# A transformer stack on one core: four token groups taken through two halves of the layers, with two pairs of layers put side by side in one stage

## The chip, the cores and the metric

The kernel runs on one core of a Trainium2 chip. The metric is the device time of one execution in microseconds (us), the median of several. The core has five engines with an instruction queue each: TensorE (PE, with its weight loads as PEld), ScalarE (ACT), VectorE (DVE), GpSimd (POOL) and SyncE (SP), which here issues the transfers.

## The reference

2048 tokens of width 128 pass four layers, each of them a macaron: half of a feed-forward layer, an attention-like layer, half of the same feed-forward layer again.

```python
x = x + 0.5 * L0_ffn(ln(x)); x = x + L0_attn(ln(x)); x = x + 0.5 * L0_ffn(ln(x))   # 16 experts; attention
x = x + 0.5 * L1_ffn(ln(x)); x = x + L1_attn(ln(x)); x = x + 0.5 * L1_ffn(ln(x))   # 8 experts; state-space scan
x = x + 0.5 * L2_ffn(ln(x)); x = x + L2_attn(ln(x)); x = x + 0.5 * L2_ffn(ln(x))   # binarised MLP; delta rule
x = x + 0.5 * L3_ffn(ln(x)); x = x + L3_attn(ln(x)); x = x + 0.5 * L3_ffn(ln(x))   # attention over a tile and experts; Mamba + attention

def L3_ffn(x):                       # x is cut into tiles of 128 tokens
    q, k, v = x @ Wq + bq, x @ Wk + bk, x @ Wv + bv
    x = x + softmax(q @ k.T * scale) @ v @ Wo + bo
    gates = softmax(x @ Wg + bg)
    hmid = relu(einsum('bsh,ehd->bsed', x, W1) + b1)          # 8 experts of width 512
    return x + einsum('bse,bseh->bsh', gates, einsum('bsed,edh->bseh', hmid, W2) + b2)

def L1_attn(x):                      # 16 states for each of 128 channels
    z, dt, C = x @ Wz, softplus(...), x @ WC ; u = silu(conv(x))
    for n in range(16):
        h_n[t] = exp(dt[t] * A_n) * h_n[t - 1] + drive_n[t]
        y[t] += C_n[t] * h_n[t]
    return ((y + D * u) * silu(z)) @ Wout
```

## The kernel before

Everything is in fp32 and in SBUF between the layers. A group is 512 tokens (`GT`), as four tiles of 128 (`T`) or two sequences of 256 (`NB`). Layer 0 is done first for all tokens. Then a hardware loop runs four times (`GROUPS`), and each round takes one group through 14 stages: `L1Ffn`, `L1Attn`, `L1Ffn`, `L2Ffn`, `L2Project`, `L2Delta`, `L2Mix`, `L2Ffn`, `L3Ffn`, `L3Mamba`, `L3Mlp`, `L3Attention`, `L3Mlp`, `L3Ffn`, and then `Stream.swap`, which copies the result to `x_out` and the next group from `x_next` to `x_res`. A stage is a class with one method for each engine; what stands in these methods is the order on the engine, written by hand. Between two stages stands a barrier, `Kit.end` (L111 to L121): all engines drain, SP clears the semaphores of the stage and sets them going again.

- `Norm` computes the layer norm; its `tensor` issues 24 bf16 matmuls with no use for the result (L311, `WARM`) ahead of the four transposes (L314).
- `Mlp` is a run of units. A unit multiplies a 128x128 block of first weights with `nT` (up, L353, 512 columns), ACT applies the function (L390 for the kind "plain"), and four 128x128 matmuls with the second weights follow (down, L366). TensorE issues up(u+1) ahead of down(u). After every `per` units DVE adds the sum to `x_res` (`take`, which is L532 for the experts).
- `L3Ffn` is norm, q, k, v (L695 to L700), scores (L705), softmax, transposes (L713), values and output (L720 to L727), router (L451, `Router`), and 32 plain units. `L1Ffn` has 16 gated units (two ups, L353 and L355).
- `L1Attn` has a head (projections, convolution, softplus in L252 to L260) and 16 steps. In a step ACT makes the decay and two scaled copies (L919, L924, L928), DVE the drive (L973), the scan (L983) and the product with C (L993), POOL a sum and a copy (L1012, L1015), TensorE the row of C (L888) and the sum over the steps (L892).
- `L2Mix` has sums over the four filtered inputs (L2566 to L2569), four hidden layers (L2511 and L2520, with gelu, L2552) and their logits (L2527), a softmax, the mixing (L2611, L2616), an rms norm and the output projection (L2532, L2536).

All stages share one scratch tensor `arena`, the eight PSUM banks, and for the weights of the experts one page `weights_page`: SP loads L3's weights into it during `L2Ffn` and L1's weights during the last `L3Ffn` of a round (`page_to_l3`, `page_to_l1`).

## Time and profile before

| | us |
|---|---|
| median of three runs (lowest, highest) | 3907.36 (3882.57, 3911.58) |
| the profiled execution, its time | 3893.32 |
| its span, first to last instruction | 3891.5 |
| mean granted TensorE clock, share of full | 0.835 |

The profile is of one execution on the one core. Its times are from the start of the span; the granted clock of a stretch is 1.00 where TensorE runs at 2.4 GHz and 0.50 where it runs at 1.2 GHz throughout. An engine's idle time before an instruction is given with what ended it.

### The profile page before, as it was taken

To read this page: it belongs to the slowest core of one execution; us is meant where nothing else is said; L and a number is where in the kernel's file an instruction comes from. 1 tells how busy PE (TensorE), PEld (TensorE's weight loads), DVE (VectorE), ACT (ScalarE), POOL (GpSimd) and SP (SyncE) were. 2 spreads that over 40 slices of the span, in tenths; PEclk is the share of its full clock that TensorE was granted. 3 is DMA by queue.
4 is the path that set the end of the run, shared out by engine and by line. 5 is a ranking of instruction groups with operands and counts; after the bars stand their busy time and mean duration, and the time that the engine had idled before them with its cause. 6 is when DMAs were issued, how large, how long until landed. Compare 5 with 4: busy or idle time off the path is not lost.

```text
span 3891.5 us, 53406 instructions
## 1 busy us (share of the span) xinstructions
PE 2887.8 (74%) x21072; PEld 1979.8 (51%) x21128; DVE 1760.5 (45%) x4611; ACT 1191.9 (31%) x2074; POOL 486.4 (12%) x484
## 2 busy tenths in 40 slices
PE   4565667386587976868878789598786886879768
PEld 3453444384255644634645456256554553556446
DVE  3525453533754154265533533744235247542442
ACT  2125453021431324333223233431223224313242
POOL 0261110061310001021100000301000003100000
PEclk9687889598797898988868889697798997868989
DMA  3240001150010000101000001010000010100001
GB/s 106 97 114 6 11 5 35 47 167 11 0 45 2 1 1 1 40 1 44 2 1 1 1 1 40 1 44 2 1 1 1 1 40 0 45 1 1 1 1 39
DMA packets 48604, 92.88 MB, mean 24 GB/s; under 512 B 4161, under 2 KB 36929, under 8 KB 46273
## 3 DMA queue, kind: packets, MB, share of 16 engines
q1 hardware_dynamic: 37104, 80.74, 5.8%
q0 software_dynamic: 11264, 8.92, 1.5%
q8 instruction: 158, 2.59, 0.3%
q14 instruction: 78, 0.63, 0.1%
HBM read 78.90 MB, written 12.32 MB: 23 GB/s over the span
## 4 chain that ended last, share of the span: by engine, by line
PE 56%; DVE 19%; ACT 8%; DMA 6%; issue 5%; POOL 3%; SPq 1%; POOLq 1%; DVEq 1%; ACTq 0%; another core or an unknown queue 0%
PE bank L366 10%; PE bank L353 10%; PE bank L311 3%; DMA between<-x_out 3%; PE bank L355 2%; DVE arena L983 2%; DMA between<-arena,route_index 2%; POOL between L1846 2%; PE bank L2106 1%; PE bank L314 1%; PE bank L2836 1%; ACT arena L919 1%; ACT arena L1317 1%; PE bank L1228 1%; PE bank L2800 1%
## 5 line engine op out<-in xcount | busy, mean ns | idle before, releaser
L366 PEld LDWEIGHTS bank<-weights_page,arena 128*128 128x128 f32 x3200 | 418.8, 192 | 202.7 <-issue 167.8
L366 PE MATMUL bank<-weights_page,arena 128*128 128x128 f32 x3200 | 425.1, 277 | 10.0 <-DVE arena L410 5.4
L353 PE MATMUL bank<-nT,weights_page 128*128 128x512 f32 x800 | 425.9, 617 | 0.0
L311 PE MATMUL bank<-ident_bf 128*128 128x256 bf16 x1440 | 243.3, 347 | 201.7 <-SPq L115 181.4
L302 POOL TENSOR_TENSOR arena<-arena,weights_sb 128x4 f32<-128x4 f32 x64 | 64.7, 1010 | 2413.1 <-DVE arena L288 1853.9
L311 PEld LDWEIGHTS bank<-ident_bf 128*128 128x128 bf16 x1440 | 173.9, 124 | 264.6 <-issue 212.8
L532 DVE SCALAR_TENSOR_TENSOR x_res<-bank,arena,x_res 128x128 f32<-128x128 f32 x512 | 143.6, 343 | 349.5 <-PE bank L366 349.5
L390 ACT ACTIVATE arena<-bank,weights_sb 128x512 f32<-128x512 f32 x288 | 197.8, 687 | 287.6 <-PE bank L353 286.9
L892 PE MATMUL bank<-arena,weights_sb 128*128 128x512 f32 x128 | 111.4, 967 | 135.0 <-DVE arena L993 135.0
L320 ACT COPY nT<-bank 128x512 f32<-128x512 f32 x60 | 35.2, 586 | 552.8 <-PE bank L314 552.8
L410 DVE SCALAR_TENSOR_TENSOR arena<-bank,weights_page,arena 128x512 f32<-128x512 f32 x128 | 96.1, 750 | 170.3 <-ACT arena L395 154.5
L395 ACT ACTIVATE arena<-bank,weights_page 128x512 f32<-128x512 f32 x128 | 87.9, 686 | 212.1 <-PE bank L355 212.0
L355 PE MATMUL bank<-nT,weights_page 128*128 128x512 f32 x288 | 147.1, 592 | 0.0
L353 PEld LDWEIGHTS bank<-nT,weights_page 128*128 128x128 f32 x800 | 127.5, 197 | 17.8 <-issue 15.9
L892 PEld LDWEIGHTS bank<-arena,weights_sb 128*128 128x128 f32 x128 | 28.2, 274 | 202.0 <-DVE arena L993 202.0
L1336 ACT ACTIVATE arena<-bank 128x512 f32<-128x512 f32 x192 | 108.6, 596 | 71.7 <-PE bank L1196 66.6
L1415 DVE TENSOR_REDUCE arena<-bank 128x2 f32<-128x512 f32 x128 | 82.9, 686 | 89.2 <-PE bank L1156 89.2
L1934 DVE TENSOR_TENSOR arena<-arena,bank 128x256 f32<-128x256 f32 x128 | 53.7, 419 | 152.2 <-ACT arena L1917 118.3
L1139 PE MATMUL bank<-ident_bf,arena 128*128 128x128 bf16 x416 | 46.9, 277 | 89.4 <-ACT arena L1306 56.7
L1846 POOL DMA_INDIRECT between<-arena,route_index x64 | 101.6, 1587 | 68.2 <-DMA between<-arena,route_index 35.4
L983 DVE TENSOR_TENSOR_SCAN arena<-arena 128x514 f32<-128x514 f32 x64 | 108.8, 1700 | 0.3
L1012 POOL TENSOR_TENSOR arena<-arena 128x512 f32<-128x512 f32 x64 | 79.8, 1247 | 137.2 <-DVE arena L973 136.9
(529 smaller groups left out, 5646.5 us busy)
## 6 DMA issues: line engine op xcount, KB each, us to landing
arena<-L_experts SPq DMA_DIRECT2D x32, 768.0 KB, 4.5
weights_page<-weights_L3f SPq DMA_DIRECT2D x16, 1024.0 KB, 7.8
weights_page<-weights_L1f SPq DMA_DIRECT2D x20, 788.0 KB, 6.6
x_next<-between SPq DMA_DIRECT2D x18, 256.0 KB, 2.9
weights_sb<-weights_resident SPq DMA_DIRECT2D x7, 609.5 KB, 7.9
between<-x_out SPq DMA_DIRECT2D x12, 256.0 KB, 2.4
n_and_scores<-arena SPq DMA_DIRECT2D x8, 288.0 KB, 2.4
weights_page<-weights_first SPq DMA_DIRECT2D x3, 727.5 KB, 9.8
```

What stands on the lines that cost most here:

```text
L311: nc.tensor.matmul(bank[:, 0:2 * P], k.identb[:, 0:P], k.identb[:, 0:2 * P], start=True, stop=True)
L353: ins = nc.tensor.matmul(k.bank[u % 2][:, :], self.first(u), self.src[:, :], start=True, stop=True)
L355: ins = nc.tensor.matmul(k.bank[2 + u % 2][:, :], self.second(u), self.src[:, :], start=True, stop=True)
L366: ins = nc.tensor.matmul(out, self.h[u % 2][:, t * P:(t + 1) * P], self.down(u), start=(i == 0 and t == 0), stop=last and not self.extra, ...
L390: nc.scalar.activation(self.h[u % 2], k.bank[u % 2][:, :], self.func, **kw)\
L395: nc.scalar.activation(self.a[u % 2], k.bank[u % 2][:, :], self.func, **kw)\
L410: ins = nc.vector.scalar_tensor_tensor(self.h[u % 2], k.bank[2 + u % 2][:, :], self.bias2(u), self.a[u % 2], ALU.add, ALU.mult)
L532: ins = nc.vector.scalar_tensor_tensor(k.x[:, t, :], y[:, t * D:(t + 1) * D], self.probs[:, t, e:e + 1], k.x[:, t, :], ALU.mult, ALU.add)
L892: nc.tensor.matmul(b[4][:, :], k.w("ident"), self.hc[(n - 1) % 2], start=(n == 1), stop=(n == self.N), skip_group_check=True).then_inc(k.s ...
L983: nc.vector.tensor_tensor_scan(self.h[n % 2].rearrange("p b s -> p (b s)"), self.a[n % 3].rearrange("p b s -> p (b s)"), self.v[n % 3].rea ...
L1336: nc.scalar.activation(self.pT[n % 2][:, i * 4 * P:(i + 1) * 4 * P], b[3 + i][:, :], ACT.Exp)\
L1846: nc.gpsimd.indirect_dma_start(dst, bass.IndirectOffsetOnAxis(ap=self.index[:, c:c + 1], axis=0), self.out[:, j, h, :], None, compute_op=A ...
```

## The change

The loop over the groups becomes a pipeline of two halves. Layers 1 and 2 are the first half, layer 3 the second. Group 0 takes the first half alone (`first_half`, 8 stages). A hardware loop of three rounds (`both`, 11 stages) takes one group through the first half and the group ahead of it, kept in `x_second`, through the second. The last group takes the second half alone (`second_half`, 6 stages). `Stream.hand_on` takes the place of `swap`, with one copy more.

In `both`, two pairs of layers share a stage by way of `Beside`: `L1Attn` with the first `L3Ffn`, and `L2Mix` followed by `L2Ffn` (`Chain`) with the second `L3Ffn`. The methods of these stages are generators, and `Beside.merge` writes the engine's queue from both in turn, up to one `yield` of the one and `lead[n]` of the other; which is done by position, alike on all engines, and once, when the program is built. The other stages of `both` stand one after another. `View` gives the layer beside its own norm tensors, a part of `arena` and the banks 4 to 7; the layer in front keeps to banks 0 to 3.

Four things come with it. The page holds L3's weights all the time, and `L1Ffn` gets its own in four blocks of 786 KB through two buffers in `arena`, issued by SP in the stage itself. `L1Attn`'s steps are staggered: in step s ACT makes state s, TensorE the row of C for state s-1, DVE scans state s-2, and TensorE sums state s-3. In `L2Mix` the four matmuls with `L2a_W1x`, which stood at the stage's start, stand by their heads, in two banks. In `L3Ffn` TensorE waits for the copy of v ahead of the scores and for the shifted logits ahead of the units.

```diff
+class View:
...
+    def __init__(self, kit, x, beside, banks=None):
+        self.kit, self.nc, self.ctx, self.x, self.beside = kit, kit.nc, kit.ctx, x, beside
+        self.identb, self.maskb, self.selb = kit.identb, kit.maskb, kit.selb
+        if beside:
+            self.n, self.nT, self.arena = kit.n_beside, kit.nT_beside, kit.arena[:, BESIDE_AT:]
+            self.bank = [kit.bank[i] for i in (4, 5, 6, 7, 6, 7, 6, 7)]
+        else:
+            self.n, self.nT, self.arena = kit.n, kit.nT, kit.arena
+            self.bank = [kit.bank[i] for i in banks or range(8)]
...
+class Beside:
...
+    def __init__(self, fore, back, lead):
+        self.fore, self.back, self.lead = fore, back, lead
...
+    def merge(self, fore, back):
+        for n, _ in enumerate(fore):
+            for _ in range(self.lead[n] if n < len(self.lead) else 1):
+                next(back, None)
+        for _ in back:
+            pass
+    def tensor(self, pe):
+        self.merge(self.fore.tensor(pe), self.back.tensor(pe))
...
+class Chain:
...
+    def tensor(self, pe):
+        for stage in self.stages:
+            yield from stage.tensor(pe)
...
+    def hand_on(self, eng, name, g, store):
...
+        k = self.k
+        if name == "sp":
+            if store:
+                eng.wait_ge(k.out_done, 16)
+                eng.sem_clear(range(k.out_done.num, k.out_done.num + 1))
+                eng.sem_inc(k.sem("out_free"), 1)
+            eng.wait_ge(k.next_in, 16)
+            eng.sem_clear(range(k.next_in.num, k.next_in.num + 1))
+            eng.sem_inc(k.sem("next_here"), 1)
+        elif name == "dve":
+            own = k.own["dve"]
+            if store:
+                eng.wait_ge(k.sem("out_free"), 1)
+                own.step(k.nc.vector.tensor_copy(k.x_out[:, :, :], k.x_second[:, :, :]))
+            own.step(k.nc.vector.tensor_copy(k.x_second[:, :, :], k.x[:, :, :]))
+            eng.wait_ge(k.sem("next_here"), 1)
+            k.nc.vector.tensor_copy(k.x[:, :, :], k.x_next[:, :, :])
+        k.end(eng, name)
+        if name == "sp":
+            if store:
+                eng.dma_start(self.dst[:, bass.ds(g, 1)].rearrange("p o t d -> p (o t) d"), k.x_out[:, :, :])\
+                    .then_inc(k.out_done, 16)
+            self.load(eng, g + 3)
...
+            if self.arrives:
+                self.arrives(pe, u)
...
+    UNIT, BLOCK = 3 * P, 4
...
+        self.block = [mem(self.BLOCK * self.UNIT) for _ in range(2)]
+        def part(u, i):
+            at = u % self.BLOCK * self.UNIT + i * P
+            return self.block[u // self.BLOCK % 2][:, at:at + P]
...
+    def arrives(self, pe, u):
+        if u % self.BLOCK == 0:
+            c = u // self.BLOCK
+            pe.wait_ge(self.k.sem(f"block_in{c % 2}"), 16 * (c // 2 + 1))
...
+        n = self.BLOCK * self.UNIT
+        for c in range(16 // self.BLOCK):
+            if c >= 2:
+                sp.wait_ge(self.k.sem("down_done"), self.BLOCK * (c - 1))
+            sp.dma_start(self.block[c % 2], self.weights[:, c * n:(c + 1) * n])\
+                .then_inc(self.k.sem(f"block_in{c % 2}"), 16)
...
+        yield
         pe.wait_ge(k.sem("qk_kept"), 2)
+        pe.wait_ge(k.sem("v_kept"), 1)
...
         self.router.tensor(pe)
-        self.mlp.tensor(pe, {1: self.router.tensor_bias})
+        yield
+        pe.wait_ge(k.sem("logits_shifted"), 1)
+        yield from self.mlp.tensor_units(pe, {1: self.router.tensor_bias, 3: self.bias_taken})
+    def bias_taken(self, pe):
+        pe.wait_ge(self.k.sem("bias_used"), 1)
...
+        for step in range(self.STEPS):
+            n = step - 1
+            if 0 <= n < self.N:
                 if n >= 2:
                     pe.wait_ge(k.sem("hc"), n - 1)
-                nc.tensor.matmul(b[5 + n % 2][:, :], k.selb[:, n * P:(n + 1) * P], self.parts,
+                nc.tensor.matmul(b[n % 2][:, :], k.selb[:, n * P:(n + 1) * P], self.parts,
                                  start=True, stop=True).then_inc(k.sem("C_row"), 1)
-            if n >= 1:
-                pe.wait_ge(k.sem("hc"), n)
-                nc.tensor.matmul(b[4][:, :], k.w("ident"), self.hc[(n - 1) % 2], start=(n == 1), stop=(n == self.N),
+            yield
+            n = step - 3
+            if 0 <= n < self.N:
+                pe.wait_ge(k.sem("hc"), n + 1)
+                nc.tensor.matmul(b[2][:, :], k.w("ident"), self.hc[n % 2], start=(n == 0), stop=(n == self.N - 1),
                                  skip_group_check=True).then_inc(k.sem("y_sum"), 1)
+            yield
         pe.wait_ge(k.sem("gated"), 1)
         for t in range(T):
-            ins = nc.tensor.matmul(b[0][:, t * D:(t + 1) * D], self.g[:, t * P:(t + 1) * P], k.w("L1a_Wout"),
+            ins = nc.tensor.matmul(b[3][:, t * D:(t + 1) * D], self.g[:, t * P:(t + 1) * P], k.w("L1a_Wout"),
...
+        for step in range(self.STEPS):
+            n = step - 2
+            if 0 <= n < self.N:
+                dve.wait_ge(k.sem("drive_full"), n + 1)
+                if n >= 2:
+                    dve.wait_ge(k.sem("hc"), n - 1)
+                nc.vector.tensor_tensor_scan(self.h[n % 2].rearrange("p b s -> p (b s)"),
+                                             self.a[n % 3].rearrange("p b s -> p (b s)"),
+                                             self.v[n % 3].rearrange("p b s -> p (b s)"), 0.0,
+                                             ALU.mult, ALU.add).then_inc(k.sem("scan"), 1)
+            yield
+            if step < self.N:
+                drive(step)
+            if 0 <= n < self.N:
+                dve.wait_ge(k.sem("scan"), n + 1)
+                dve.wait_ge(k.sem("C_row"), n + 1)
+                if n >= 2:
+                    dve.wait_ge(k.sem("y_sum"), n - 1)
+                nc.vector.scalar_tensor_tensor(self.two(self.hc[n % 2]), self.h[n % 2][:, :, 0:SEQ],
+                                               self.prep.inv[:, n:n + 1], self.two(b[n % 2][:, :]), ALU.mult, ALU.mult)\
+                    .then_inc(k.sem("hc"), 1)
+            yield
...
-        hidden = [b[i] for i in (1, 2, 6, 7)]
-        for h in range(H2):
-            nc.tensor.matmul(hidden[h][:, :], k.w("L2a_W1x"), k.nT[:, :], start=True, stop=False)
...
         for h in range(H2 + 1):
             if h < H2:
-                nc.tensor.matmul(hidden[h][:, :], k.row("L2a_W1s", h * P, (h + 1) * P, hi=64), self.stT,
+                o = b[1 + h % 2]
+                nc.tensor.matmul(o[:, :], k.w("L2a_W1x"), k.nT[:, :], start=True, stop=False)
+                nc.tensor.matmul(o[:, :], k.row("L2a_W1s", h * P, (h + 1) * P, hi=64), self.stT,
                                  start=False, stop=True).then_inc(k.sem("h1_made"), 1)
...
-        to_l3 = [l1_ffn, l1_attn, l1_ffn, l2_ffn, L2Project(kit, s2), L2Delta(kit, s2), L2Mix(kit, s2), l2_ffn]
-        in_l3 = [l3_ffn, L3Mamba(kit, s3), L3Mlp(kit, s3, "m", False), L3Attention(kit, s3),
-                 L3Mlp(kit, s3, "a", True), l3_ffn]
-        stages = to_l3 + in_l3
-        page_to_l3 = 3
-        page_to_l1 = len(stages) - 1
+        second = View(kit, kit.x_second, False)
+        l1_ffn, l1_attn, l2_ffn = L1Ffn(kit, dram["weights_L1f"]), L1Attn(kit, of_l1), L2Ffn(kit, binarised)
+        l3_ffn = L3Ffn(View(kit, kit.x_second, True))
+        s2, s3 = L2State(kit, of_l2), L3State(second, of_l3)
+        project, delta, mix = L2Project(kit, s2), L2Delta(kit, s2), L2Mix(kit, s2)
+        l2_last = L2Ffn(View(kit, kit.x, False, (0, 1, 0, 0, 2, 2, 3, 3)), binarised)
+        middle = [L3Mamba(second, s3), L3Mlp(second, s3, "m", False), L3Attention(second, s3),
+                  L3Mlp(second, s3, "a", True)]
+        first_half = [l1_ffn, Alone(l1_attn), l1_ffn, Alone(l2_ffn), project, delta, Alone(mix), Alone(l2_ffn)]
+        second_half = [Alone(l3_ffn)] + middle + [Alone(l3_ffn)]
+        both = [l1_ffn, Beside(l1_attn, l3_ffn, (1, 2, 1, 2)), l1_ffn, Alone(l2_ffn)] + middle + \
+            [project, delta, Beside(Chain(mix, l2_last), l3_ffn, (1, 1, 1, 1, 1, 1, 2, 2, 2, 2, 2, 3, 2, 2, 2, 2))]
...
-            with eng.Fori(0, GROUPS) as g:
-                for n, stage in enumerate(stages):
-                    if name == "sp" and n == page_to_l3:
-                        load_page(kit, eng, dram["weights_L3f"])
+            for stage in first_half:
+                method(stage)(eng)
+                kit.end(eng, name)
+            stream.hand_on(eng, name, -1, False)
+            with eng.Fori(0, GROUPS - 1) as g:
+                for stage in both:
                     method(stage)(eng)
-                    if name == "sp" and n == len(to_l3) - 1:
-                        page_loaded(kit, eng)
-                    if name == "sp" and n == page_to_l1:
-                        used = -(-dram["weights_L1f"].shape[1] // (2 * P))
-                        eng.wait_ge(kit.sem("down_done"), used)
-                        load_page(kit, eng, dram["weights_L1f"])
-                        page_loaded(kit, eng)
                     kit.end(eng, name)
-                stream.swap(eng, name, g)
+                stream.hand_on(eng, name, g, True)
+            for stage in second_half:
+                method(stage)(eng)
+                kit.end(eng, name)
+            stream.last(eng, name, GROUPS - 1)
             stream.finish(eng, name)
```

In TensorE's queue, the steps of `L1Attn` before (L888 is the row of C, L892 the sum):

```order
L888 MATMUL bank<-arena,head_rows_bf 128x512
L892 MATMUL bank<-arena,weights_sb 128x512
L888 MATMUL bank<-arena,head_rows_bf 128x512
L892 MATMUL bank<-arena,weights_sb 128x512
L888 MATMUL bank<-arena,head_rows_bf 128x512
```

and the same place in `both` now (L1123 is the row of C, L1129 the sum, L521 and L534 a unit of `L3Ffn`):

```order
L1123 MATMUL bank<-arena,head_rows_bf 128x512
L521 MATMUL bank<-nT_beside,weights_page 128x512
L534 MATMUL bank<-weights_page,arena 128x128 x4
L1129 MATMUL bank<-arena,weights_sb 128x512
L521 MATMUL bank<-nT_beside,weights_page 128x512
L534 MATMUL bank<-weights_page,arena 128x128 x4
L1123 MATMUL bank<-arena,head_rows_bf 128x512
```

A step now has two whole units between its own two matmuls. ACT's queue in the same steps (L1164 the decay, L1169 and L1175 the scaled copies, L559 the unit's relu):

```order
L559 ACTIVATE arena<-bank,weights_sb 128x512
L1164 ACTIVATE arena<-arena,l_A 128x2x256
L1169 ACTIVATE arena<-arena,l_rest 128x512
L559 ACTIVATE arena<-bank,weights_sb 128x512
L1175 ACTIVATE arena<-arena,l_small 128x512
L559 ACTIVATE arena<-bank,weights_sb 128x512
```

No table load stands between these. TensorE's queue in `L2Mix` before, from its start to its logits:

```order
L2511 MATMUL bank<-nT,weights_sb 128x512 x4
L2514 MATMUL bank<-weights_sb,arena 64x128 x4
L2520 MATMUL bank<-arena,weights_sb 128x512 x2
L2527 MATMUL bank<-weights_sb,arena 128x4 x4
L2520 MATMUL bank<-arena,weights_sb 128x512
L2527 MATMUL bank<-weights_sb,arena 128x4 x4
```

and in the merged stage, from the first head on (L2784 is the matmul that was L2511, L2785 was L2520, L2792 was L2527; L906, L915 and L922 are the attention of `L3Ffn`):

```order
L2784 MATMUL bank<-nT,weights_sb 128x512
L2785 MATMUL bank<-arena,weights_sb 128x512
L906 MATMUL bank<-arena 128x256 x4
L2784 MATMUL bank<-nT,weights_sb 128x512
L2785 MATMUL bank<-arena,weights_sb 128x512
L2792 MATMUL bank<-weights_sb,arena 128x4 x4
L915 MATMUL bank<-weights_sb,arena 128x128 x8
```

The attention of the one layer stands between the heads of the other.

## Rows read from the trace of the kernel before

**Rows 1.** The page: busy time by engine, share of the span, instructions.

```profile
PE 2887.8 (74%) x21072; PEld 1979.8 (51%) x21128; DVE 1760.5 (45%) x4611; ACT 1191.9 (31%) x2074; POOL 486.4 (12%) x484
```

**Rows 2.** Windows, `L1Attn` in rounds 2 to 4: from:to, length, busy (instructions), clock.

```profile
2443.30:2525.60 82.30, 43.43 (x91) 14.45 (x92) 68.67 (x91) 38.45 (x57) 36.65 (x34) 0.65 0.00 0
...
sum 247.20, PE 130.20 PEld 43.54 DVE 205.94 ACT 115.34 POOL 109.89; mean PE 43.40 PEld 14.51 DVE 68.65 ACT 38.45 POOL 36.63
```

**Rows 3.** Windows, the first `L3Ffn` of rounds 1 to 3, in sum.

```profile
sum 276.30, PE 253.81 PEld 180.87 DVE 59.16 ACT 88.80 POOL 3.02; mean PE 84.61 PEld 60.29 DVE 19.72 ACT 29.60 POOL 1.01
```

**Rows 4.** Windows, the second `L3Ffn` of rounds 1 to 3, in sum.

```profile
sum 273.30, PE 250.70 PEld 178.78 DVE 59.22 ACT 84.84 POOL 3.02; mean PE 83.57 PEld 59.59 DVE 19.74 ACT 28.28 POOL 1.01
```

**Rows 5.** Windows, `L2Mix` with the `L2Ffn` behind it, rounds 2 to 4.

```profile
sum 178.30, PE 116.31 PEld 73.19 DVE 69.98 ACT 50.81 POOL 3.02; mean PE 38.77 PEld 24.40 DVE 23.33 ACT 16.94 POOL 1.01
```

**Rows 6.** Timeline, last steps of `L1Attn`: start, length, engine, line, [idle before].

```profile
2511.81 1.77 DVE L983 TENSOR_TENSOR_SCAN arena<-arena 128x514 f32<-128x514 f32 x1
...
2514.75 1.76 DVE L983 TENSOR_TENSOR_SCAN arena<-arena 128x514 f32<-128x514 f32 x1
...
2518.47 0.75 DVE L993 SCALAR_TENSOR_TENSOR arena<-arena,l_inv,bank 128x512 f32<-128x512 f32 x1
...
2524.65 0.69 DVE L1001 TENSOR_TENSOR x_res<-x_res,bank 128x512 f32<-128x512 f32 x1 [2.17 <-PE bank L896]
```

**Rows 7.** Timeline, units of the second `L3Ffn` of round 3.

```profile
3081.79 1.05 PE L366 MATMUL bank<-weights_page,arena 128*128 128x128 f32 x8
...
3082.68 1.02 PE L353 MATMUL bank<-nT,weights_page 128*128 128x512 f32 x2
...
3083.54 1.05 PE L366 MATMUL bank<-weights_page,arena 128*128 128x128 f32 x8
...
3083.74 0.69 ACT L390 ACTIVATE arena<-bank,weights_sb 128x512 f32<-128x512 f32 x1 [1.06 <-PE bank L353]
...
3084.70 1.13 DVE L532 SCALAR_TENSOR_TENSOR x_res<-bank,arena,x_res 128x128 f32<-128x128 f32 x4 [3.08 <-PE bank L366]
```

**Rows 8.** Timeline, head of that `L3Ffn`, which starts at 3043.7.

```profile
3072.07 3.76 PE L353 MATMUL bank<-nT,weights_page 128*128 128x512 f32 x4
...
3072.99 0.23 ACT L471 ACTIVATE arena<-arena 128x32 f32<-128x32 f32 x1 [2.71 <-DVE arena L486]
...
3074.16 0.69 ACT L390 ACTIVATE arena<-bank,weights_sb 128x512 f32<-128x512 f32 x1 [0.94 <-PE bank L353]
```

**Rows 9.** Timeline, head of `L1Attn` in round 3, which starts at 2443.3.

```profile
2467.93 1.28 ACT L919 ACT_TABLE_LOAD   x1 [8.78 <-DVE arena L965]
...
2470.66 0.69 DVE L973 SCALAR_TENSOR_TENSOR arena<-arena 128x512 f32<-128x512 f32 x1 [2.83 <-ACT arena L924]
```

**Rows 10.** Timeline, `L2Mix` in round 3, which starts at 2710.8.

```profile
2727.32 1.87 PE L2527 MATMUL bank<-weights_sb,arena 128*128 128x4 f32 x8
...
2729.12 2.07 PE L2520 MATMUL bank<-arena,weights_sb 64*128 64x512 f32 x2
...
2740.83 3.79 DVE L2616 TENSOR_REDUCE arena<-arena 128x128 f32<-128x512 f32 x4
```

**Rows 11.** Transfers on SP's queue: size, median us from issue to landing.

```profile
arena<-L_experts SPq DMA_DIRECT2D x32, 768.0 KB, 4.5
...
weights_page<-weights_L1f SPq DMA_DIRECT2D x20, 788.0 KB, 6.6
```

**Rows 12.** Timeline, head of the first `L1Ffn` of round 2, which starts at 1641.1.

```profile
1644.93 4.90 PE L311 MATMUL bank<-ident_bf 128*128 128x256 bf16 x24 [6.69 <-issue]
...
1651.86 1.10 PE L353 MATMUL bank<-nT,weights_page 128*128 128x512 f32 x2
```

**Rows 13.** Timeline, units of the same `L1Ffn`.

```profile
1668.62 1.05 PE L366 MATMUL bank<-weights_page,arena 128*128 128x128 f32 x8
...
1671.23 1.05 PE L366 MATMUL bank<-weights_page,arena 128*128 128x128 f32 x8
```

**Rows 14.** Timeline, DVE at the `swap` of round 3.

```profile
3134.67 0.43 DVE L170 COPY x_out<-x_res 128x512 f32<-128x512 f32 x1 [0.57 <-SPq L163]
```

315 lines of the change are left out of this document (222 added, 93 removed).

## The prediction

> **What bounds the kernel now.** I read the busy shares first: TensorE works 74% of the span, VectorE 45%, ScalarE 31% [rows 1]. No engine is full, so I went on to windows cut at the barriers, one for each stage. There the reader is to see two kinds of stage. `L3Ffn` is TensorE's: 84.6 us busy of 92.1 on average, with VectorE at 19.7 and ScalarE at 29.6 [rows 3]. `L1Attn` is VectorE's: 68.7 us of 82.4, with TensorE at 43.4, and that at a granted clock of 0.65, so that its matmuls at full clock would need less [rows 2]. `L2Mix` with the `L2Ffn` behind it takes 59.4 us and keeps no engine full: TensorE 38.8, VectorE 23.3 [rows 5]. Then I read the timelines inside these stages for the period of the inner loops and for how long each needs before its loop begins, since the loops can be laid over each other and the heads, which are chains from engine to engine, only in part.
>
> **The sum that the merges work on.** Three rounds hold three merged stages of each kind. The first kind takes the place of `L1Attn` (247.2 us in three rounds [rows 2]) and the first `L3Ffn` (276.3 [rows 3]), together 523.5, or 174.5 a time. The second takes the place of `L2Mix` with `L2Ffn` (178.3 [rows 5]) and the second `L3Ffn` (273.3 [rows 4]), together 451.6, or 150.5 a time.
>
> **The first merged stage, step by step.** A unit of `L3Ffn` takes 1.75 us on TensorE once it runs at 2.4 GHz (3081.79 to 3083.54), of which a 512-column fp32 matmul is 0.86 (3082.68 to 3083.54) [rows 7]. A step of `L1Attn` adds one such matmul, 0.86, and a bf16 one, for which I take a third of it, 0.29. With two units in a step TensorE needs 2 x 1.75 + 0.86 + 0.29 = 4.65 us. VectorE needs 2.94 for its own three operations (2511.81 to 2514.75) [rows 6] and half of a take of 1.13 [rows 7], 3.5 in all. ScalarE needs three operations and two relus at 0.69 each [rows 7], 3.4. So TensorE sets the step, and in the step order every operation of the other two has most of a step of slack: the row of C is asked for one step after the product that frees its bank, and the sum one step after its operand. 16 steps are 74.4 us. Ahead of them stand both heads. `L3Ffn` alone has its first up at 28.4 us (3072.07, stage from 3043.7) [rows 8], `L1Attn` alone its first drive at 27.4 (2470.66 from 2443.3) [rows 9]. Both are chains; following the queues, VectorE's softplus (ending at the table load of 2467.93 [rows 9], some 10 us) stands ahead of the layer beside's x and router, and TensorE reaches its first unit at 43 to 44 us, between the longer head (28.4) and the sum (55.8). I take 45 with something for matmuls at 1.2 GHz. In the first units the bias of the router makes TensorE wait some 3 us. Behind the last unit stand the last product, the sum, the output and the barrier, 7.1 us as now (2518.47 to the next start at 2525.6 [rows 6]), with one more row of C and a take (1.13 [rows 7]) 9.3. That is 45 + 74.4 + 3 + 9.3 = 132 us, where 174.5 stood. The bounds are 122 (a head of 38, no detour) and 145 (the heads in sum, 55.8).
>
> **The second merged stage.** The lead numbers lay 21 of the 32 units into `L2Mix` and `L2Ffn` and leave 11 behind. The head is longer: the three sums of VectorE at the start (6.9 us; the mixing's own at 2740.83 is 3.79 [rows 10]) stand ahead of the other layer's norm, and the attention and the four hidden layers alternate on TensorE and ScalarE. I come to 44 for the first unit and take 46. Then 32 x 1.75 = 56 us of units, 3 of router bias, 2 of the mix's output, 13.2 of `L2Ffn` on TensorE (24 warming matmuls 2.8, transposes 0.7, four units 7.0, its bias rows 1.7, one wait for gelu 1.0), 5 where ScalarE's square waits for the mixing while two relus stand behind it in its queue, 4 of smaller waits of that kind, and 2.2 for take and barrier: 131.4, say 132, where 150.5 stood. The bounds are 118 and 145.
>
> A price of the alternation is ScalarE's table loads. A load takes 1.28 us and the next function follows at once (2467.93, and the drive 1.45 us after it ends) [rows 9]; between the router's exp and the first relu there is none [rows 8]. In the queue as it is now built there are seven loads in the second merged stage where five stood, three in the first where four stood, and none in the steps. So the loads cost about one more a round, 1.28 us of ScalarE, three in all, and I count it with the waits. The Trainium skill, page "ScalarE: Activation LUTs", section "What ACT_TABLE_LOAD costs", gives 1283 ns for the load and some 1380 ns more for a drain, 2.66 us a switch; by that, an estimate, three more switches would be 8.0 us and not 3.8. The trace agrees with the first figure and shows no such drain.
>
> **The rest of the change.**
> - `hand_on` for `swap`: three times a third copy, 0.43 us [rows 14], and a first hand-on that was not there, against the last swap that is gone: +1.4 us.
> - `L1Ffn` asks for its first weights 10.8 us after the stage's start (1651.86 from 1641.1) [rows 12], and a block of this size lands in 4.5 to 6.6 us [rows 11], behind at most two issues of 0.4. Blocks three and four are asked for when a buffer is free, three units of 2.61 us, 7.8 us, ahead of their use [rows 13]. I count nothing; the work that hides it is those units. If they did not, it would be up to 1 us on two blocks in eight stages, +16.
> - `L2Mix` by itself, once (`first_half`): its eight passes with the first hidden weights were hidden behind VectorE's sums and now stand between the heads, where a pair costs up to 2.07 us [rows 10]; TensorE may get its clock back in turn. Between 0 and +8, I take +6. In the merged stages it is in the head.
> - `L3Ffn` by itself, twice: the wait for v's copy and the wait for the shifted logits, whose matmuls ran at 3.76 us for two ups in that time [rows 8]: about 2 us each, +4.
> - The loading of 4.2 MB where 3.2 stood, behind layer 0's experts: 0 to +3, I take +2.
> - The first `L1Ffn` behind the loop's jump has TensorE idle 6.69 us before its first matmul for nothing that the trace shows [rows 12]; such jumps are two where three were, and that stage takes 58.4 where its like takes 54.2: -4.
>
> Together +9.4 us. L3's weights are no longer loaded in a round, and that was hidden.
>
> **The forecast.** 3 x (174.5 - 132) = 127.5 and 3 x (150.5 - 132) = 55.6 (from the unrounded sums) are 183 us. From the profiled execution's 3893.3 this leaves 3893.3 - 183.1 + 9.4 = 3719.6. That execution lies 14 us under the median of the runs, and I add half of it: **3727 us**. About 1% (39 us) is what a measurement of this kernel can tell from no change.
>
> **The rivals.**
> 1. *The chains add up.* Queues are in order, so a wait of one layer holds the other. If the heads stood in full (55.8 in the first stage and as much in the second) and each cost a further 7 us of waits among the steps, each pair would lose some 18 us: 3727 + 54 = 3781. For it: both heads use all engines. Against it: in the queue the segments alternate, and the steps have slack.
> 2. *The overlap is better*, both stages near their lower bounds: 132 - 122 = 10 and 132 - 118 = 14, three times, 72 us: 3655. For it: TensorE at full clock in the heads, where it has twice the work. Against it: softplus in VectorE's queue is there either way.
> 3. *The blocks of L1's weights come late.* With SP's transfers beside each other a block took 6.6 us and not 4.5 [rows 11]; if the three waits behind the first block cost 5 us each in eight stages, +120: 3847. Against it is the 7.8 us above.
> 4. *Slower than before: lockstep.* In the steps of the first merged stage TensorE waits in each for VectorE's product and VectorE for TensorE's row and sum. If that went once round with nothing overlapped, a step were 2.94 + 2 x 1.75 + 1.15 = 7.6 us and more with the handing over, say 8: 128 us of steps, a stage of 185 for 174.5, and likewise the second at 160 for 150.5. That gives 3893 + 31 + 29 + 9 = 3962. It decides from a step of about 7.3 us. Against it is the staggering, by which neither waits for what is made in the same step.
>
> **How the numbers follow.** The forecast's own case (stages of 122 to 140) has 0.70, rival 1 0.12, rival 2 0.08, rival 3 0.03, rival 4 0.03, and 0.04 is left for a gain that is eaten up by something I do not see. The low end is both stages at their lower bounds with the rest at its own, 3645, and the high end both at 145 with the rest at +34, 3823; I draw both in a little, to 3652 and 3812, which leaves out under 2 in 10. Faster by over 1% are the first four cases: 0.93; within 1%: 0.04; slower: 0.03.
>
> **What would show it.** In the profile after: six merged stages of 120 to 145 us; inside the first kind TensorE at a granted clock of 1.00 with a step of 4.6 to 5 us and no long wait; the first unit 43 to 48 us into each; in the second kind one wait of about 5 us at the mixing, and eleven units alone at its end; `L1Ffn` as long as before. The prediction is wrong if the steps take 6 us or more, if TensorE waits for `arena<-weights_L1f`, or if a merged stage's head passes 56 us.

## The result and the profile after

The changed kernel takes 3711.86 us (median of four runs, 3700.15 to 3722.99), the kernel before in the same comparison 3895.79 (3882.57 to 3911.58): a ratio of 0.9526, 95% interval 0.9471 to 0.9581. The prediction was 3727. The profiled execution after is one of 3708.71 us.

The page of the profile after, span and busy time by engine, to be laid beside [rows 1]:

```profile
span 3706.9 us, 53295 instructions
PE 2826.4 (76%) x21057; PEld 1970.1 (53%) x21128; DVE 1753.1 (47%) x4614; ACT 1186.5 (32%) x2077; POOL 470.4 (13%) x484
```

VectorE's and ScalarE's busy times are the same within 8 us, TensorE's is 61 us less, and the span is 185 us less. So 61 us of the gain are matmuls that ran at a higher clock, and 124 are time in which TensorE was idle. The windows of the kernel after, cut at the barriers, for the first merged stage (`L1Attn` with `L3Ffn`) in the three rounds (from:to, length, busy time of PE, PEld, DVE, ACT and POOL, clock):

```profile
1352.30:1478.00 125.70, 109.17 (x518) 72.56 (x524) 85.08 (x156) 64.84 (x105) 32.79 (x35) 0.92 0.00 1
2022.70:2149.80 127.10, 111.89 (x518) 74.55 (x524) 85.06 (x156) 64.82 (x105) 32.79 (x35) 0.91 0.00 1
2710.70:2836.10 125.40, 110.15 (x518) 73.48 (x524) 85.05 (x156) 64.73 (x105) 32.81 (x35) 0.92 0.00 1
```

Against [rows 2, 3] one stage of 126.1 us stands where 174.5 stood. TensorE's busy time falls from 43.4 + 84.6 = 128.0 to 110.4: its granted clock in `L1Attn` was 0.65 and is 0.92 here. The same view for the second merged stage (`L2Mix`, `L2Ffn` and `L3Ffn`):

```profile
1835.30:1963.60 128.30, 113.34 (x572) 77.90 (x572) 42.64 (x118) 46.58 (x71) 2.01 (x2) 0.91 0.00 1
2514.10:2649.90 135.80, 121.13 (x572) 81.90 (x572) 42.68 (x118) 46.69 (x71) 2.01 (x2) 0.85 0.00 1
3199.80:3331.30 131.50, 116.95 (x572) 80.08 (x572) 42.64 (x118) 46.58 (x71) 2.02 (x2) 0.88 0.00 1
```

131.9 where 150.5 stood [rows 4, 5]. The same code takes 128.3 us at a clock of 0.91 and 135.8 at 0.85; that scatter comes back below.

The stage of round 3 once more, its head and its units apart (the same view):

```profile
2710.70:2751.70 41.00, 31.01 (x136) 20.42 (x137) 28.15 (x68) 13.03 (x24) 2.54 (x3) 0.82 0.00 0
2760.00:2827.30 67.30, 66.77 (x342) 46.30 (x348) 49.68 (x73) 47.88 (x76) 28.90 (x30) 1.00 0.00 1
```

Inside the first merged stage of round 3, the timeline of TensorE at the head and then in the last steps (start, length, line, [idle before]):

```profile
2728.80 1.97 PE L906 MATMUL bank<-arena 128*128 128x256 f32 x8 [0.87 <-DVE arena L983]
...
2735.77 1.97 PE L915 MATMUL bank<-weights_sb,arena 128*128 128x128 f32 x8 [5.01 <-DVE arena L994]
...
2751.73 2.90 PE L521 MATMUL bank<-nT_beside,weights_page 128*128 128x512 f32 x3 [0.89 <-DVE arena L658]
...
2816.41 1.02 PE L1129 MATMUL bank<-arena,weights_sb 128*128 128x512 f32 x2
2817.27 1.02 PE L521 MATMUL bank<-nT_beside,weights_page 128*128 128x512 f32 x2
2818.13 1.05 PE L534 MATMUL bank<-weights_page,arena 128*128 128x128 f32 x8
2819.02 0.38 PE L1123 MATMUL bank<-arena,head_rows_bf 128*128 128x512 bf16 x1
2819.23 1.02 PE L521 MATMUL bank<-nT_beside,weights_page 128*128 128x512 f32 x2
2820.09 1.05 PE L534 MATMUL bank<-weights_page,arena 128*128 128x128 f32 x8
2820.98 1.02 PE L1129 MATMUL bank<-arena,weights_sb 128*128 128x512 f32 x2
...
2826.42 1.05 PE L534 MATMUL bank<-weights_page,arena 128*128 128x128 f32 x8
```

The first unit stands 41.0 us into the stage (41.7 and 42.6 in rounds 1 and 2). From sum to sum (L1129) a step takes 4.57 us at a granted clock of 1.00, and no row in it has idle time in brackets: TensorE goes from unit to unit without a wait. The last unit is done about 0.9 us after 2826.42, and 8.8 us later the stage ends. So the stage is 41.0 + 75.6 + 8.8 = 125.4.

In the second merged stage of round 3, the timeline of all engines, at the first unit and around the mixing:

```profile
3246.25 3.76 PE L521 MATMUL bank<-nT_beside,weights_page 128*128 128x512 f32 x4
...
3259.75 3.80 DVE L2900 TENSOR_REDUCE arena<-arena 128x128 f32<-128x512 f32 x4
...
3263.59 0.63 ACT L2832 ACTIVATE arena<-arena 128x512 f32<-128x512 f32 x1 [5.76 <-DVE arena L2900]
3264.12 1.25 ACT L559 ACTIVATE arena<-bank,weights_sb 128x512 f32<-128x512 f32 x2
...
3264.84 1.16 PE L534 MATMUL bank<-weights_page,arena 128*128 128x128 f32 x8 [4.24 <-ACT arena L559]
3265.84 1.85 PE L521 MATMUL bank<-nT_beside,weights_page 128*128 128x512 f32 x2
3267.49 1.92 PE L534 MATMUL bank<-weights_page,arena 128*128 128x128 f32 x8
```

The first unit is 46.4 us in (3246.25 from 3199.8). In round 1 it is 44.1 us in and in round 2 it is 52.2: the scatter of these stages lies in their heads, whose clocks were 0.81, 0.66 and 0.76, and what stands behind the first unit took 84.2, 83.6 and 85.1 us. VectorE is at the mixing's sum, ScalarE's square waits for it at the head of its queue, the two relus behind it wait although their operands are there, and TensorE waits 4.24 us for the relus. The wait costs more than its own length. In this round the up (L521) and the down (L534) that follow took 1.85 and 1.92 us, where the same groups in the steps above took 1.02 and 1.05, so they ran at 1.2 GHz; in each of the three rounds two groups behind the wait were slow, and cost 1.5 to 1.7 us more.

What stands outside the merged stages, `L2Mix` alone and `L3Ffn` alone (twice), windows after:

```profile
1226.80:1278.30 51.50, 27.26 (x64) 13.93 (x64) 20.09 (x39) 12.31 (x15) 0.00 (x0) 0.50 0.00 0
3333.20:3429.20 96.00, 87.13 (x432) 62.22 (x432) 19.69 (x65) 29.63 (x49) 1.01 (x1) 0.86 0.02 6
3610.60:3703.30 92.70, 83.65 (x432) 59.43 (x432) 19.76 (x65) 28.25 (x48) 1.01 (x1) 0.91 0.00 1
```

And `L2Mix` alone in the kernel before (first group) and `L3Ffn` (the second of round 3), the same view:

```profile
1218.30:1259.80 41.50, 22.98 (x64) 13.78 (x64) 20.10 (x39) 12.32 (x15) 0.00 (x0) 0.58 0.00 0
3043.70:3134.40 90.70, 82.90 (x432) 59.19 (x432) 19.76 (x65) 28.25 (x48) 1.01 (x1) 0.92 0.09 36
```

`L2Mix` alone has become 10.0 us longer, `L3Ffn` alone 5.3 and 2.0. Of an `L3Ffn` the part in which TensorE is idle (length less its busy time) has grown only from 7.8 to 8.9 and 9.1 us; the rest of the 5.3 is the same matmuls at a lower clock. The first `L1Ffn` of rounds 1 to 3 took 55.1, 57.2 and 58.9 us, where 58.0, 58.4 and 57.8 had stood, all behind the loop's jump; in round 1 the jump is gone.

The transfers of L1's blocks, size and median us to landing, against [rows 11]:

```profile
arena<-weights_L1f SPq DMA_DIRECT2D x32, 768.0 KB, 4.5
```

The books, in us of the profiled executions: 3 x (174.5 - 126.1) = 145.3 and 3 x (150.5 - 131.9) = 56.0 are 201.3 won. Lost are 10.0 (`L2Mix` alone), 5.5 (the two `L3Ffn` alone, 188.7 for 92.1 + 91.1) and 2.9 (the experts' stage with the larger page, 140.6 for 137.7); won again are 2.8 at the first `L1Ffn` of the rounds. That leaves 185.7, and the executions differ by 184.6. The balance is closer than its terms: of the stages whose code is the same, the four `L2Delta` took 5.2 us more and the four `L2Project` 4.8 less.

### The profile page after: what moved, and what is told of

It is laid out like the page before. It is cut to its first block, busy times and chain, and to the rows that moved or that the text cites. A ratio compares the mean times of both kernels' runs of the same rounds, so it can differ in the third digit from the quotient of the medians.

```text
span 3706.9 us, 53295 instructions
## 1 busy us (share of the span) xinstructions
PE 2826.4 (76%) x21057; PEld 1970.1 (53%) x21128; DVE 1753.1 (47%) x4614; ACT 1186.5 (32%) x2077; POOL 470.4 (13%) x484
## 4 chain that ended last, share of the span: by engine, by line
PE 60%; DVE 17%; ACT 7%; DMA 6%; issue 4%; POOL 3%; SPq 1%; POOLq 1%; DVEq 1%; ACTq 0%; another core or an unknown queue 0%
PE bank L534 11%; PE bank L521 10%; PE bank L464 3%; DMA between<-x_out 3%; PE bank L523 3%; DMA between<-arena,route_index 2%; POOL between L2108 2%; PE bank L2368 1%; ACT arena L1579 1%; PE bank L3125 1%; PE bank L467 1%; PE bank L1129 1%; PE bank L1490 1%; PE bank L3089 1%; PE bank L2637 1%
## 5 line engine op out<-in xcount | busy, mean ns | idle before, releaser
L534 PEld LDWEIGHTS bank<-weights_page,arena 128*128 128x128 f32 x2176 | 290.6, 196 | 153.6 <-issue 117.8
L534 PE MATMUL bank<-weights_page,arena 128*128 128x128 f32 x2176 | 294.1, 280 | 17.8 <-ACT arena L559 13.9
L521 PE MATMUL bank<-nT_beside,weights_page 128*128 128x512 f32 x512 | 279.5, 632 | 5.4 <-DVE arena L658 4.3
L559 ACT ACTIVATE arena<-bank,weights_sb 128x512 f32<-128x512 f32 x288 | 195.8, 686 | 242.8 <-PE bank L521 242.3
L580 DVE SCALAR_TENSOR_TENSOR arena<-bank,weights_sb,arena 128x512 f32<-128x512 f32 x128 | 96.0, 750 | 170.3 <-ACT arena L564 170.3
L534 PEld LDWEIGHTS bank<-arena 128*128 128x128 f32 x1024 | 132.6, 191 | 68.4 <-issue 49.8
L705 DVE SCALAR_TENSOR_TENSOR x_second<-bank,arena,x_second 128x128 f32<-128x128 f32 x256 | 72.0, 344 | 199.5 <-PE bank L534 196.7
L564 ACT ACTIVATE arena<-bank,weights_sb 128x512 f32<-128x512 f32 x128 | 87.9, 686 | 212.1 <-PE bank L523 212.0
L534 PE MATMUL bank<-arena 128*128 128x128 f32 x1024 | 136.6, 276 | 6.1 <-DVE arena L580 5.4
L521 PE MATMUL bank<-nT,arena 128*128 128x512 f32 x256 | 132.4, 599 | 0.0
L523 PE MATMUL bank<-nT,arena 128*128 128x512 f32 x256 | 130.7, 592 | 0.0
L1401 PE MATMUL bank<-ident_bf,arena 128*128 128x128 bf16 x416 | 46.1, 275 | 91.1 <-ACT arena L1568 57.6
L521 PEld LDWEIGHTS bank<-nT_beside,weights_page 128*128 128x128 f32 x512 | 90.2, 203 | 32.9 <-issue 28.4
```

Of the source, the lines that this page charges most:

```text
L521: ins = nc.tensor.matmul(k.bank[u % 2][:, :], self.first(u), self.src[:, :], start=True, stop=True)
L523: ins = nc.tensor.matmul(k.bank[2 + u % 2][:, :], self.second(u), self.src[:, :], start=True, stop=True)
L534: ins = nc.tensor.matmul(out, self.h[u % 2][:, t * P:(t + 1) * P], self.down(u), start=(i == 0 and t == 0), stop=last and not self.extra, ...
L559: nc.scalar.activation(self.h[u % 2], k.bank[u % 2][:, :], self.func, **kw)\
L564: nc.scalar.activation(self.a[u % 2], k.bank[u % 2][:, :], self.func, **kw)\
L580: ins = nc.vector.scalar_tensor_tensor(self.h[u % 2], k.bank[2 + u % 2][:, :], self.bias2(u), self.a[u % 2], ALU.add, ALU.mult)
```

## The experiments

Each kernel is the changed one with the edit shown. In each comparison the ratio is to the kernel before, on the same chip.

### Undoing the merges

```diff
-Beside(l1_attn, l3_ffn, (1, 2, 1, 2))
+Alone(l1_attn), Alone(l3_ffn)
```

> The pipeline as changed, but L1Attn and the first L3Ffn of a round stand one after the other with a barrier between; the second merge stays. Theory (the gain is TensorE's work laid under L1Attn's VectorE steps): the pair takes 82 + 95 = 177 us where the merged stage took 126.1 on average in the profile after, so 51 us a round, 153 in all: about 3865 us, 0.992 of before. Rival (most of the gain comes from the pipeline itself: no page loads, fewer barriers): under 3760.

Measured 3868.87 us (3866.91 to 3880.73), ratio 0.9949, 0.9932 to 0.9967.

```diff
-Beside(Chain(mix, l2_last), l3_ffn, (1, 1, 1, 1, 1, 1, 2, 2, 2, 2, 2, 3, 2, 2, 2, 2))
+Alone(mix), Alone(l2_ffn), Alone(l3_ffn)
```

> Only the second merge undone: L2Mix, L2Ffn and the second L3Ffn one after the other. Theory: 51.5 + 17.1 + 94.4 = 163 us where the merged stage took 131.8, so 31 a round, 94 in all: about 3806 us, 0.977 of before. Rival as above: under 3740.

Measured 3814.54 us (3802.13 to 3830.33), ratio 0.9793, 0.9769 to 0.9817.

Both edits together:

> Both merges undone, all else of the change kept. Theory: the two prices add, 3712 + 153 + 94 = 3959 us, so slower than before (1.016), since the edits that only serve the merges (the hidden matmuls by their heads, the two waits in L3Ffn) then cost 10 us a round and 4 us a stage with nothing to hide them. Rival (the pipeline gains by itself): at or below 3896.

Measured 3970.46 us (3956.69 to 3981.0), ratio 1.0193, 1.0165 to 1.022. The windows of this kernel for `L1Attn` and `L3Ffn` apart, in round 1:

```profile
1368.20:1449.70 81.50, 40.39 (x92) 13.93 (x92) 68.61 (x91) 38.45 (x57) 36.58 (x34) 0.68 0.00 0
1449.70:1545.20 95.50, 86.54 (x432) 61.60 (x432) 19.67 (x65) 28.33 (x48) 1.02 (x1) 0.88 0.00 1
```

The first merge is worth 3868.9 - 3711.9 = 157 us, the second 103, and the two together 259: they add up. The pipeline without them is 1.9% slower than the kernel before (some 75 us). The windows show where: `L1Attn` takes 81.5 as before, but `L3Ffn` alone has the waits and the four banks that the merge needs, and takes 95.5 for 92.1 [rows 3], and `L2Mix` its 10 us more. In the profiled executions (spans 3979.2 and 3891.5) the four `L2Mix` bring 39 us and the eight `L3Ffn` 29, of which 10 are idle time of TensorE and the rest matmuls at a lower clock; the remaining 20 lie in stages whose code is the same. So in the changed kernel these edits pay only because the stages they were made for are merged; where a stage still stands alone, they are a loss.

### The stages that stand alone, in their form of before

```diff
 # L2Mix, in first_half only
+        if self.early:
+            for h in range(H2):
+                nc.tensor.matmul(b[self.hid[h]][:, :], k.w("L2a_W1x"), k.nT[:, :], start=True, stop=False)
 # L3Ffn, in second_half only, with eight banks of its own
-        pe.wait_ge(k.sem("v_kept"), 1)
+        if k.beside:
+            pe.wait_ge(k.sem("v_kept"), 1)
...
-        pe.wait_ge(k.sem("logits_shifted"), 1)
+        if k.beside:
+            pe.wait_ge(k.sem("logits_shifted"), 1)
```

> The change, but where L2Mix and L3Ffn stand alone (once and twice) they have their old forms: the hidden matmuls at the start in four banks, eight banks for L3Ffn and no wait for v's copy and the shifted logits. Theory: L2Mix from 51.5 back to 41.5 and the two L3Ffn from 96.0 and 92.7 to about 91.5, so 16 us less: about 3696 us. Rival (clock states differ between stages by chance, these edits cost nothing): 3712, with L2Mix alone still near 50.

Measured 3704.81 us (3682.01 to 3717.28), ratio 0.952, 0.9503 to 0.9537. The windows of this kernel for `L2Mix` alone and the two `L3Ffn` alone:

```profile
1224.70:1266.10 41.40, 22.90 (x64) 13.80 (x64) 20.08 (x39) 12.31 (x15) 0.00 (x0) 0.58 0.00 0
3314.80:3403.50 88.70, 80.90 (x432) 57.86 (x432) 19.77 (x65) 29.51 (x49) 1.01 (x1) 0.94 0.02 7
3586.80:3676.70 89.90, 82.52 (x432) 58.67 (x432) 19.68 (x65) 28.34 (x48) 1.01 (x1) 0.92 0.00 1
```

All three are back where they were, 20 us in this profile (of the fastest execution of the kernel, 3682.01). For `L2Mix` that shows the cause. For `L3Ffn` it shows a part: of the 10.1 us of the two stages only 2.7 are idle time of TensorE (8.9 and 9.1 us before the edit, 7.8 and 7.4 with it), and 7.4 are the same matmuls at clocks of 0.94 and 0.92 for 0.86 and 0.91. Whether the waits have a part in that clock is not shown. The median fell by 7 us where 16 were expected, which is no more than its scatter. The timeline of TensorE says why `L2Mix` alone lost more than I allowed, first a row of the changed kernel and then one of this:

```profile
1238.80 2.07 PE L2785 MATMUL bank<-arena,weights_sb 64*128 64x512 f32 x2
```

```profile
1234.30 2.15 PE L2793 MATMUL bank<-arena,weights_sb 64*128 64x512 f32 x4 [0.67 <-ACT arena L2826]
```

Each hidden matmul costs 2.07 us at 1.2 GHz where it stands now, and there are four: 8 us on the chain. At the stage's start they had filled the time of VectorE's three sums, and with them there the first two heads (L2793 here, L2785 there) ran at 2.4 GHz, 2.15 us for both where one now takes 2.07; the last 2 us come from there, and the stage's clock was 0.58 and not 0.50.

### What sets the step of the first merged stage

```diff
# per step, behind the product with C
+                if self.more:
+                    nc.vector.tensor_tensor(self.ab, self.u, self.zs, ALU.mult).then_inc(k.sem("more"), 1)
```

> The change, with one more VectorE operation of 0.69 us (tensor by tensor, 128x512 fp32) in each of the 16 steps of the first merged stage; it computes nothing that is used. Theory (TensorE sets the step of 4.57 us, VectorE has about a microsecond of it free): the stage stays at 125 to 129 us. Rival (the engines go in lockstep): plus 0.69 x 16 = 11 us a stage, 33 in all.

```diff
# per step, behind the row of C
+                    nc.tensor.matmul(b[3][:, :], k.w("ident"), self.u, start=True, stop=True)
```

> The change, with one more fp32 matmul of 512 columns in each of the 16 steps of the first merged stage, into a bank that nobody reads. Theory (TensorE sets the step): plus 0.86 x 16 = 13.8 us a stage, 41 in all, the step 5.43 us. Rival (VectorE or a round of waits sets the step): plus less than 5 a stage.

Windows of the first merged stage, with the operation on VectorE (round 1; the others took 128.1 and 127.8) and with the one on TensorE (round 1; the others took 138.6):

```profile
1347.40:1475.60 128.20, 110.88 (x518) 73.43 (x524) 92.76 (x172) 64.79 (x105) 35.36 (x35) 0.89 0.00 1
```

```profile
1361.10:1502.00 140.90, 126.43 (x549) 81.35 (x556) 84.88 (x156) 64.80 (x105) 33.23 (x35) 0.90 0.00 1
```

VectorE's busy time rises by 7.7 us and the stage by 1.9 on average (at a clock of 0.89 where it was 0.92); TensorE's 16 matmuls of 0.86 are 13.8, and the stage rises by 13.3. The totals, of one run each, were 3723.0 and 3759.1. The timelines of TensorE are plainer than the stages. With the operation on VectorE a step is 4.57 us as before:

```profile
2819.12 1.02 PE L1129 MATMUL bank<-arena,weights_sb 128*128 128x512 f32 x2
...
2823.69 1.02 PE L1129 MATMUL bank<-arena,weights_sb 128*128 128x512 f32 x2
```

With the added matmul (it reads as L1129 here) it is 5.43 us, which is 4.57 + 0.86:

```profile
2857.01 1.02 PE L1129 MATMUL bank<-arena,weights_sb 128*128 128x512 f32 x2
...
2862.44 1.02 PE L1129 MATMUL bank<-arena,weights_sb 128*128 128x512 f32 x2
```

A loop in lockstep would have paid for both. TensorE sets the step, and VectorE has slack for at least one operation more.

### The mixing one segment earlier

```diff
# L2Mix.vector
-        yield
         p4 = self.p.rearrange("p (t h) s -> p t h s", t=T)
...
         ins.then_inc(k.sem("mixed"), 1)
         yield
+        yield
```

> The change, with one yield moved in L2Mix's VectorE order: the mixing stands before units 2 and 3 of L3Ffn in VectorE's queue, not behind them; ScalarE's square stays where it was. Theory (TensorE idles 4.2 us in the second merged stage because the square holds ScalarE's queue until VectorE has mixed): that wait goes and the stage falls by about 4 us, 12 in all: 3700 us. Rival (the router's bias, which the mixing now holds up, takes its place): stage unchanged, the wait at the fourth unit's start.

Measured 3706.6 us (3700.27 to 3725.07), ratio 0.952, 0.949 to 0.955. The windows of the second merged stage of this kernel (round 1; rounds 2 and 3 took 125.3), then TensorE's waits for the relus in it, and the timeline's row of ScalarE's square:

```profile
1849.30:1974.70 125.40, 115.08 (x572) 79.18 (x572) 42.70 (x118) 46.58 (x71) 2.01 (x2) 0.89 0.00 1
```

```profile
PE bank L534 <- ACT arena L559: 0.4, 1, 0.4
```

```profile
3265.78 0.62 ACT L2832 ACTIVATE arena<-arena 128x512 f32<-128x512 f32 x1
```

The square waits for nothing now, and of the 4.6 us in two waits of the changed kernel one of 0.4 is left. The stage took 125.4, 125.3 and 125.3 us where it had taken 128.3, 135.8 and 131.5, on average 6.6 less and 20 in all. Not all of it is the edit's. Behind the first unit the stage takes 79.0, 78.9 and 78.9 us for 84.2, 83.6 and 85.1, which is 5.4 less: the wait of 4.24, and with it the slow matmuls behind it. The other 1.2 are the heads, in which nothing was changed: all three are 46.4 us here, the head of 52.2 is not among them. TensorE's idle time says the same, 10.3 us in each round for 14.5 to 15.0. So the wait at the mixing came from the order in one queue. The median moved by 5 where 12 were expected, and the profiled span not at all (3708.4 for 3706.9): other stages, whose code is the same, took some 21 us more, at a mean clock of 0.849 for 0.852.

### Warming matmuls left out

This kernel joins the last two edits, and leaves out the 24 warming matmuls of the norms of `L3Ffn` in the first merged stage and of `L2Ffn` in the second.

```diff
+        l3_cold.norm.WARM = 0
+        l2_last.norm.WARM = 0
```

> The old forms of L2Mix and L3Ffn where they stand alone, the mixing earlier, and no 24 warming matmuls where TensorE is busy anyway (the norm of the layer beside in the first merged stage, the norm of L2Ffn in the second). Theory: 16 + 12 + up to 3 x (2.8 + 2.8) = 17, so about 3670 us, 0.942 of before. Rival (the warming matmuls fill a wait that is there anyway, or the clock falls without them): about 3685.

Measured 3683.38 us (3680.76 to 3698.73), ratio 0.9469, 0.9446 to 0.9492: the rival's number. The first merged stage took 127.7 on average, 1.6 more than with the warming matmuls, though 2.8 us of work are gone. Its waits of TensorE have a new row,

```profile
PE bank L467 <- DVE n_beside L448: 2.0, 1, 2.0
```

that is, TensorE now waits 2.0 us (2.5 in rounds 1 and 2) for VectorE's norm, which the matmuls had filled. The transposes behind them (L467, from `n_beside`) start 7.0 us into the stage either way, and the matmuls that follow are slower without them: the first took 1.97 us for 1.07, and from the transposes to the first matmul with `nT_beside` (L894) it was 6.5 to 7.2 us for 5.1. So both halves of the rival are seen: the wait was there anyway, and the clock fell. The second merged stage went from 125.3 to 123.6 on average, with 1.4 us more of idle time in place of the 2.8 of work.

### The convolution out of the softmax's way

```diff
# L1Attn.vector: the copy and four taps, ahead of the rows of C
+        dve.wait_ge(k.sem("nT"), 1)
+        <convolution>
         dve.wait_ge(k.sem("C_made"), 1)
...
         yield
-        <convolution>
         yield
```

> L1Attn's convolution (a copy and four taps, 3.2 us of VectorE) is moved ahead of the rows of C in VectorE's queue, where VectorE has nothing to do for 2.4 us, and so out of the place ahead of L3Ffn's softmax, where TensorE waited 5.0 us in the first merged stage. If that order in one queue is what made the wait, the wait falls to 2 to 3 us (the exp of the scores is ready about a microsecond ahead of where the convolution ended), the first unit starts some 2.3 us earlier (38.7 us into the stage for 41.0), and the stages take 123 to 125 us for a mean of 126.1, the total about 3705. The rival: the softplus behind it, or the rows of C which now come 0.9 us later, set the head, and the stages stay at 125.5 to 127.5.

One run of 3723.01 us. The windows of its first merged stages in rounds 1 and 3 (round 2: 125.5):

```profile
1363.10:1485.90 122.80, 111.15 (x524) 73.01 (x524) 85.12 (x156) 64.62 (x105) 32.80 (x35) 0.92 0.00 1
...
2726.20:2851.30 125.10, 112.97 (x524) 74.43 (x524) 85.18 (x156) 64.63 (x105) 32.80 (x35) 0.90 0.00 1
```

TensorE's timeline at the same place in round 3, where 5.01 us stood:

```profile
2744.40 3.45 PE L906 MATMUL bank<-arena 128*128 128x256 f32 x8 [0.98 <-ACT arena L951]
2749.63 0.66 PE L915 MATMUL bank<-weights_sb,arena 128*128 128x128 f32 x4 [1.78 <-DVE arena L994]
2750.82 1.12 PE L915 MATMUL bank<-weights_sb,arena 128*128 128x128 f32 x4 [0.53 <-DVE arena L994]
...
2767.96 1.19 PE L521 MATMUL bank<-nT_beside,weights_page 128*128 128x512 f32 x1 [0.89 <-DVE arena L658]
```

The wait fell to 2.3 us, as expected. The stages are 2.9, 1.6 and 0.3 us shorter, 124.5 on average, which is in the theory's range; TensorE's idle time in them fell by 3.6 us, and its matmuls took 2.0 more. Round 3 shows where: its first unit is at 41.8 us (2767.96 from 2726.2) and not at the 38.7 expected, as part of the scores' matmuls (L906, 3.45 us) ran at half the clock; in the changed kernel the same eight took 1.97. The total is 18 us above the 3705 expected. The second merged stages, whose code is the same, took 6 us more here in all. With everything together:

> All that gained in the runs so far: L2Mix and L3Ffn alone in the form of the kernel before, the mixing one segment earlier, no warming matmuls for the norm of L2Ffn in the second merged stage (but the warming ones of the first merged stage are there again), and the convolution first. Against best_of_both (3683.4, ratio 0.9469) the first merged stages give back their 1.6 us and win 2.3: 124 us for 127.7, three times, 11 us in all: about 3672, ratio 0.944. The rival: such edits move the granted clock of the stages behind them more than they gain, and the total stays between 3680 and 3700.

Measured 3680.8 us (3673.18 to 3693.07), ratio 0.9458, 0.9439 to 0.9478. The first merged stages took 122.8, 125.7 and 122.8, the second ones 127.0, 129.2 and 124.6. This is the lowest median of the study, 0.7% below the changed kernel (0.9458 to 0.9526, whose intervals just touch), though not to be told from the one without the convolution's move (0.9469). The total is in the rival's range and misses the 3672. The stages show a part of each: the first merged stages met their 124 us, and the second ones took 3 us a stage more, at clocks of 0.85 to 0.89 where they had been 0.89 to 0.91. Whether the edits moved those clocks or chance did is not shown.

## Why the prediction was right, point by point

The prediction of 3727 stands 15 us above the median, and its bounds hold it. Its mechanism is the one that the experiments show: TensorE's work in a step sets the merged loop, and the heads overlap in part. That the total is so near owes something to terms that miss in opposite directions. The first merged stages won 18 us more than forecast, the rest of the change cost 6 more, and 7 had been added for the scatter of the runs. The sizes are these.

- **First merged stage**, 132 forecast, 126.1 measured. The step was right in what sets it (TensorE, shown by the two added operations) and in size, 4.57 for 4.65; the difference is the row of C, counted at 0.29 and 0.21 in the timeline (2819.02 to 2819.23). The head was 41.0 to 42.6 us and not 45, below the 43 to 48 that I had named as a sign. Following the queues had given 43 to 44 without anything for matmuls at 1.2 GHz, and the head has such matmuls, at a clock of 0.82 in round 3; so the path that I followed was too long, and which piece of it is open. The bias and the steps together took 75.6 for 77.4; TensorE's wait at the bias was 0.7 us, and most of what I had put down to it is the bias's own matmuls and first units at 1.2 GHz. The tail was 8.8 for 9.3.
- **Second merged stage**, 132 forecast, 131.9 measured. That the mean is so exact is luck: the three stages took 128.3, 135.8 and 131.5, and their first units stood at 44.1, 52.2 and 46.4 us for the 46 forecast. The wait at the mixing was 4.24 for 5, and the smaller waits behind the first unit came to 1.7 in round 3 and not 4; matmuls at 1.2 GHz, in the first units and behind the wait, which the sum had at nothing, made up for it.
- **`L2Mix` alone** was the step that missed: +6, at most +8, and it was +10.0. I had counted the four hidden matmuls that come onto the chain, and took TensorE's clock as a possible gain; it fell instead, from 0.58 to 0.50, and two heads that had run at 2.4 GHz ran at 1.2.
- **`L3Ffn` alone**: +4 for the two, and 5.5 against the averages of before. In the kernels with the waits these stages took 92.6 to 97.1 us with 8.6 to 9.4 of it idle time of TensorE, without them 88.7 to 93.2 with 7.3 to 7.8. So the waits themselves cost about 1.4 each, and the rest is a clock that scatters.
- **The larger page**: +2, and 2.9 (the same stage took 137.4 to 141.6 in the other kernels with the page). **`L1Ffn`'s blocks**: nothing, and TensorE nowhere waits for `arena<-weights_L1f`, a block of which lands in 4.5 us. **The jump**: -4, and -2.8. **`hand_on`**: +1.4, and +0.5 with the end of the program.
- **Table loads** were counted with the waits at 1.28 us each, three more in the kernel; no wait in TensorE's list is put down to one, so whether they cost even that stays open. In ScalarE's timeline of the kernel with the convolution moved, the function stands 1.30 us behind the start of its load:

```profile
2741.84 1.28 ACT L1151 ACT_TABLE_LOAD   x1
2743.14 0.63 ACT L1151 ACTIVATE arena<-arena 128x512 f32<-128x512 f32 x1
```

  The Trainium skill, page "ScalarE: Activation LUTs", section "What ACT_TABLE_LOAD costs", has a drain of some 1380 ns besides; this trace has none, and the measurement decides.
- **The rivals.** Heads in sum (55.8) would have shown a first unit at 56 us; it stands at 41.0 to 42.6 and at 44.1 to 52.2. In three of the experiments one second stage each had it at 55.0, at a head's clock of 0.62, with the stage's idle time of TensorE the same within 0.5 us; so that was slow matmuls and not heads that stopped overlapping, and the other two stages of the same kernels have 46.4. Late blocks would have shown in TensorE's waits. Lockstep was tried directly and fell: the added operation on VectorE left the step at 4.57. The better overlap, 3655, named the lower head, and the first kind of stage went six tenths of the way there; the second kind did not. The kernels with the queues put in a better order reached 3681, so part of that rival could be had, by a better order.

## What to carry to other kernels

Two stages laid over each other cost the larger of their loops and a good deal less than the sum of their heads, and the estimate for the merged loop is the sum of one engine's work in a step, checked by adding one operation to each engine in turn. What a merge needs (fewer banks, operands asked for later, waits at fixed places) costs time wherever the stage still runs by itself: keep a form of it for that place. In the merged queues look for an operation that stands at the head of one engine's queue for a late operand while ready work of the other stage stands behind it; moving one segment there was worth 5.4 us of 132. Count with more than the wait itself: the matmuls behind this one of 4.24 us ran at 1.2 GHz and cost another 1.5 to 1.7 us.
